# Experts: the low half of three in four routed blocks made on VectorE instead of GpSimd

## What was changed

The low half h_lo of a block is h_f - h_hi, one subtraction of 128x512 values. It was made by GpSimd for all 46 blocks of a chunk. Now GpSimd makes it for the two shared blocks and for every fourth routed block (13 of 46), and VectorE for the other 33; VectorE makes that of block j-1 after its two products of block j. The signal of the low half is split in two, and TensorE (before a down product) and VectorE (before it writes h_f again) wait for the one that belongs to the block. The subtraction of x2t's low half moves ahead of GpSimd's routed blocks.

```diff
@@ -44,6 +44,8 @@
 SE = 16
 SR = 128 // SE
 SB = EI // SR
+PL = RS + RR // RU
+VL = RB - PL
 NS = NE // SE
 
 
@@ -199,7 +201,8 @@
         s_g, s_u = sem("gate_ready"), sem("up_ready")
         s_rwe = sem("routing_expanded")
         s_sg, s_gup = sem("silu_ready"), sem("gate_times_up")
-        s_h, s_hh, s_hl = sem("hidden_ready"), sem("hidden_high"), sem("hidden_low")
+        s_h, s_hh, s_hl = sem("hidden_ready"), sem("hidden_high"), sem("hidden_low_by_pool")
+        s_hlv = sem("hidden_low_by_vector")
         s_d = sem("down_done")
         s_yc, s_yt, s_fin, s_out = sem("y_copied"), sem("y_transposed"), sem("output_made"), sem("output_stored")
 
@@ -245,6 +248,21 @@
         def after(c, use):
             return before(c, use) + 1
 
+
+        def by_pool(j):
+            return j < RS or (j - RS) % RU == RU - 1
+
+        def wait_low(eng, c, j):
+
+            if j < 0:
+                c, j = c - 1, j + RB
+            if isinstance(c, int) and c < 0:
+                return
+            done = sum(by_pool(i) == by_pool(j) for i in range(j + 1))
+            if by_pool(j):
+                eng.wait_ge(s_hl, c * PL + done)
+            else:
+                eng.wait_ge(s_hlv, c * VL + done)
 
         @block.sync
         def _(sp):
@@ -447,22 +465,15 @@
             low(0, 0)
             low(1, 1)
             deviation2(NC - 1)
-            for k in range(RU):
-                low(RS + k, k)
-                if k == 1:
-                    x2t_low(NC - 1)
-            with pool.Fori(1, RR // RU) as turn:
-                r = turn * RU
-                for k in range(RU):
-                    low(r + (RS + k), k)
+            x2t_low(NC - 1)
+            with pool.Fori(0, RR // RU) as turn:
+                low(turn * RU + (RS + RU - 1), RU - 1)
 
             with pool.Fori(1, NC) as c:
                 low(c * RB, 0)
                 low(c * RB + 1, 1)
                 with pool.Fori(0, RR // RU) as turn:
-                    r = turn * RU
-                    for k in range(RU):
-                        low(c * RB + r + (RS + k), k)
+                    low(c * RB + turn * RU + (RS + RU - 1), RU - 1)
 
 
         @block.scalar
@@ -872,9 +883,15 @@
                 dve.wait_ge(s_u, n + 1)
                 v.tensor_tensor(gu[:, k % 2, :], sg[:, k % 2, :], bank(2 + k % 2), ALU.mult).then_inc(s_gup, 1)
 
-            def hidden(n, k, routed):
+            def low(c, j, k):
+                n = c * RB + j
+                wait(dve, s_hh, n + 1)
+                wait(dve, s_d, n - 1)
+                v.tensor_tensor(h_lo[:, k % 2, :], h_f[:, k % 2, :], h_hi[:, k % 2, :], ALU.subtract).then_inc(s_hlv, 1)
+
+            def hidden(n, k, at, routed):
                 wait(dve, s_gup, n + 1)
-                wait(dve, s_hl, n - 1)
+                wait_low(dve, *at)
                 if routed is None:
                     v.tensor_copy(h_f[:, k % 2, :], gu[:, k % 2, :]).then_inc(s_h, 1)
                 else:
@@ -891,12 +908,14 @@
 
             def block(c, r):
                 gate_up(c * RB + (RS + r), r)
-                hidden(c * RB + (RS + r), r, (c, r))
+                hidden(c * RB + (RS + r), r, (c, r), (c, r))
+                if not by_pool(RS + r - 1):
+                    low(c, RS + r - 1, r + 1)
 
             def shared_blocks(c):
                 for k in range(RS):
                     gate_up(c * RB + k, k)
-                    hidden(c * RB + k, k, None)
+                    hidden(c * RB + k, k, (c, k - RS), None)
 
 
             shared_blocks(0)
@@ -1197,8 +1216,8 @@
                 t.matmul(bank(4 + q % 2), onehot_s[:, q, :], rwt[:, bass.ds(c * CT, CT)],
                          start=True, stop=True).then_inc(s_rwe, 1)
 
-            def down(n, k, block, start=False, stop=False):
-                wait(pe, s_hl, n + 1)
+            def down(c, j, k, block, start=False, stop=False):
+                wait_low(pe, c, j)
                 split_product(bank(6), bass.ds(2 * WC + block * 128, 128), h_hi[:, k % 2, :], h_lo[:, k % 2, :],
                               start, stop).then_inc(s_d, 1)
 
@@ -1216,7 +1235,7 @@
                     expand(c, r // SB + 1)
                 if r == 0:
                     wait(pe, s_yc, c)
-                down(n + r, r, RR + r if r < RS else r - RS, start=r == 0)
+                down(c, r, r, RR + r if r < RS else r - RS, start=r == 0)
 
 
             gate_and_up(0, 0, 0, RR)
@@ -1238,7 +1257,7 @@
             with pe.Fori(1, NC) as c:
                 for k in range(RS):
                     gate_and_up(c * RB + k, c, k, RR + k)
-                    down(c * RB + k - 2, k, RR - 2 + k, stop=k == 1)
+                    down(c, k - 2, k, RR - 2 + k, stop=k == 1)
                     if k == 0:
                         expand(c, 0)
                 for r in range(RR):
@@ -1246,7 +1265,7 @@
                 y_transpose(c - 1)
 
             for k in range(2):
-                down(NC * RB - 2 + k, k, RR - 2 + k, stop=k == 1)
+                down(NC, k - 2, k, RR - 2 + k, stop=k == 1)
             y_transpose(NC - 1)
 
 
```

## The program it belongs to

```python
def _mlp(x, gw, uw, dw):
    return jax.nn.silu(x @ gw.T) * (x @ uw.T) @ dw.T
...
rw = _route(x, gate_w, gate_bias)            # (tokens, 64), 8 of them not zero
expert_out = jax.vmap(lambda gw_, uw_, dw_: _mlp(x, gw_, uw_, dw_))(Wg, Wu, Wd)
routed = jnp.einsum('eth,te->th', expert_out, rw)
shared = _mlp(x, Sg, Su, Sd)
out = (routed + shared).reshape(B, S, H)
```

## Baseline

| | |
|---|---|
| median of 3 runs | 1125.15 us (1115.29 to 1131.98) |
| profiled execution | 1113.78 us, span 1112.0 us |
| PE busy over the span | 1041.8 us (94%) |
| DVE | 757.8 us (68%) |
| ACT | 608.8 us (55%) |
| POOL | 598.3 us (54%) |
| 365 to 385 us (first chunk of the experts) | PE 17.19, DVE 18.96, POOL 9.27 us busy of 20 |
| 385 to 405 us (first chunk of the experts) | PE 17.68, DVE 17.34, POOL 10.44 us busy of 20 |
| 700 to 800 us (a later stretch of the experts) | PE 99.53, DVE 68.52, ACT 55.58, POOL 56.96 us busy of 100, granted clock 1.00 |

### One profiled run, no edit

How to read it: one execution, slowest core, us unless ns; L and a number is a source line. 1 busy time by engine, 2 the same in 40 slices (tenths; PEclk the granted TensorE clock), 3 DMA queues, 4 the chain that set the end, 5 groups by cost and what they waited for, 6 DMA issues and landing times.

```text
span 1112.0 us, 25062 instructions
## 1 busy us (share of the span) xinstructions
PE 1041.8 (94%) x8112; PEld 492.1 (44%) x8112; DVE 757.8 (68%) x1424; ACT 608.8 (55%) x1085; POOL 598.3 (54%) x657
## 2 busy tenths in 40 slices
PE   5888988988997899999999999999999999999997
PEld 3555555555554333344444444344444444434443
DVE  2467767767677876666666766666676676666665
ACT  4555555555455545555555555555555555555554
POOL 6156456456413455555555555555555555555554
PEclk9999989989899999999999999999999999999999
DMA  4022121121000000000000000000000000000000
GB/s 128 11 65 56 52 62 53 50 62 53 14 3 1 1 1 1 1 1 1 10 0 0 9 0 0 0 9 0 0 9 0 0 0 9 0 0 9 0 0 19
DMA packets 22651, 19.21 MB, mean 17 GB/s; under 512 B 2001, under 2 KB 21457, under 8 KB 22609
## 3 DMA queue, kind: packets, MB, share of 16 engines
q1 hardware_dynamic: 22608, 18.65, 5.9%
HBM read 16.55 MB, written 2.10 MB: 17 GB/s over the span
## 4 chain that ended last, share of the span: by engine, by line
PE 61%; DVE 3%; ACT 2%; POOL 2%; issue 1%; POOLq 0%; DVEq 0%; ACTq 0%
PE ps L1182 21%; PE ps L1184 19%; PE ps L1183 19%; POOL k_st L444 2%; DVE p_s L873 1%; DVE p_s L879 1%; ACT q_st L638 1%; DVE p_s L884 1%; ACT p_s L633 0%; PE ps L1197 0%; PE ps L1209 0%; DVE score L751 0%; ACT L556 0%; DVE rwcat L812 0%; DVE top_b L766 0%
## 5 line engine op out<-in xcount | busy, mean ns | idle before, releaser
L444 POOL TENSOR_TENSOR k_st<-p_s,q_st 128x512 f16<-128x512 f32 x368 | 427.8, 1162 | 350.6 <-ACT q_st L638 264.3
L873 DVE TENSOR_TENSOR p_s<-p_s,ps 128x512 f32<-128x512 f32 x368 | 253.0, 688 | 216.3 <-PE ps L1184 205.7
L633 ACT ACTIVATE p_s<-ps 128x512 f32<-128x512 f32 x368 | 219.6, 597 | 329.8 <-PE ps L1184 329.8
L1182 PE MATMUL ps<-x2t_hi,w_hi 128*128 (+1 forms) x736 | 279.7, 380 | 2.3 <-ACT rwt L562 1.2
L1183 PE MATMUL ps<-x2t_lo,w_hi 128*128 (+1 forms) x736 | 279.7, 380 | 0.0
L1184 PE MATMUL ps<-x2t_hi,w_lo 128*128 (+1 forms) x736 | 279.6, 380 | 0.0
L884 DVE TENSOR_TENSOR p_s<-p_s,ps 128x512 f32<-128x512 f32 x352 | 241.8, 687 | 15.0 <-DVE p_s L873 0.2
L638 ACT ACTIVATE q_st<-p_s 128x512 f16<-128x512 f32 x368 | 228.8, 622 | 7.9 <-DVE p_s L884 7.6
L1182 PE MATMUL ps<-q_st,w_hi 128*128 128x512 f16 x368 | 142.0, 386 | 14.0 <-POOL k_st L444 13.9
L1184 PE MATMUL ps<-q_st,w_lo 128*128 128x512 f16 x368 | 139.6, 379 | 0.0
L1183 PE MATMUL ps<-k_st,w_hi 128*128 128x512 f16 x368 | 139.6, 379 | 0.0
(11 more groups left out here) (129 smaller groups left out, 1054.3 us busy)
## 6 DMA issues: line engine op xcount, KB each, us to landing
w_in<-w_all_dram SPq DMA_DIRECT2D x48, 184.0 KB, 2.3
x_in<-x_dram SPq DMA_DIRECT2D x8, 256.0 KB, 3.1
cnt<-ctx_dram SPq DMA_DIRECT2D x8, 256.0 KB, 2.8
m_in<-mask_dram SPq DMA_DIRECT2D x8, 256.0 KB, 2.9
out_dram<-xn SPq DMA_DIRECT2D x8, 256.0 KB, 2.3
sel_s<-sel_dram SPq DMA_DIRECT2D x1, 512.0 KB, 6.6
onehot_s<-onehot_dram SPq DMA_DIRECT2D x1, 128.0 KB, 6.4
cst<-consts_dram SPq DMA_DIRECT2D x1, 98.0 KB, 3.1
```

The source lines that it names most:

```text
L444: g.tensor_tensor(h_lo[:, k % 2, :], h_f[:, k % 2, :], h_hi[:, k % 2, :], ALU.subtract).then_inc(s_hl, 1)
L633: a.activation(sg[:, k % 2, :], bank(k % 2), ACT.Silu).then_inc(s_sg, 1)
L873: v.tensor_tensor(gu[:, k % 2, :], sg[:, k % 2, :], bank(2 + k % 2), ALU.mult).then_inc(s_gup, 1)
L1182: t.matmul(out, w_hi[:, w_at], a, start=start, stop=False)
```

## Forecast, written ahead of the run

A loop over two blocks, ending in GpSimd's subtraction, paces TensorE; the change adds 0.32 us 22 times per chunk: 49 us over seven chunks plus 14 for the first, 63 in all, about 1186; forecast 1185 us, range 1152 to 1212.

## On the chip

New time over old: 1.062, so slower.

The changed kernel takes 1185.6 us (median of 4 runs, 1182.3 to 1189.28) where the kernel before takes 1120.22 us (1114.33 to 1131.98): a ratio of 1.062, 95% interval 1.054 to 1.069. It is slower, by 65.4 us. The forecast was 1185 us.

What follows compares the result with a forecast made beforehand.

Steps and rivals of the forecast that it cites:

- a loop over two blocks: Routed experts: last up matmul to down product 2.32 us, on to the next last up matmul 1.73, together 4.05 us.
- load: VectorE's own work in the experts: 1.94 us per block, forecast to stay just below the new pace of 2.18.
- 22 loops per chunk: Every second routed block always carries a VectorE subtraction, so a chunk pays 22 times 0.32 us, 7.0 us.
- the forecast's sum: VectorE's second product ends at 703.24, subtraction adds 0.69, down product starts at about 703.98, 0.32 us later.
- The strongest way to the other side: VectorE's subtraction takes 0.35 us, not 0.69; time stays near 1125 us; chance within 2% 0.09, over 2% faster 0.04.

## Afterwards

### Why the prediction was right

**The main cause.** The low half of a block was moved to VectorE behind both of VectorE's products of the next block. So it comes 0.32 us later than from GpSimd, although the subtraction itself is faster there (684 ns against 1162), and the down product that needs it starts 2.64 us after the last up matmul instead of 2.32. Two blocks take 4.38 us instead of 4.05. These are single pairs of blocks; on average over the later chunks it is 2.66 us instead of 2.30, a step of 0.36 us. With only the order on VectorE changed, the subtraction between the two products, the kernel took 1134.2 us instead of 1185.6; a chunk after the first took 95.1 us against 101.3, and 93.7 in the kernel before.

**What set the pace.** The forecast said that TensorE, 99.53 us busy in 100, was nevertheless paced by a loop over two blocks that ends with the low half. That held. The changed kernel leaves TensorE's work alone and yet runs 417 matmuls in 100 us instead of 451, and TensorE's idle time before a down product, 14.0 us before, became 59.6 us. The kernel before shows the wait too: from a down product to the next last up matmul eight matmul starts take 1.73 us, 0.216 each, so the 18 matmuls of two blocks would take an estimated 3.9 us without a wait, and they took 4.05.

**The path, in part misread.** The forecast led the loop of the kernel before from the last up matmul through VectorE's products. The rows show another way there: last gate matmul (start 700.69 us), ScalarE's silu (701.10), ScalarE's high half of the block before (701.60), GpSimd's subtraction (702.44 to 703.61), down product (703.66). VectorE was not on it: its product for that high half had ended at 701.29, 0.31 us before the high half began (0.38 on average over the later chunks), and its second product of the next block began only at 702.55, after GpSimd had started. It is the change that put VectorE's two products on the path. The size is not hurt by this: the forecast compared where the subtraction ends on either engine (703.61 and an estimated 703.93), and the old path and the new one begin and end in TensorE's one queue.

**Why not load.** With the low half left on GpSimd and as many subtractions of the same size added to VectorE, for which nothing waited, the kernel took 1124.87 us, a ratio of 1.0035 (0.999 to 1.008), with VectorE busy 90.81 of 100 us in the later chunks. That is more than the 80.93 of the changed kernel.

**Which blocks count.** The forecast took 22 loops per chunk at 0.32 us, 7.0 us, since GpSimd's every fourth block relieves only the loop of the odd blocks. Measured: 7.6 us per chunk, as the step was 0.36 us on average and not 0.32. With all odd low halves on GpSimd and 22 of 33 left on VectorE, the 38 blocks in the middle of a chunk took 83.39 us against 83.34 with 33, and 76.51 in the kernel before. So the number of subtractions on VectorE is not what counts, as two loops would have it. That kernel as a whole took 1193.58 us. Its trace shows instructions loaded anew at each new chunk, and VectorE started the next turn of its loop 2.87 to 3.12 us after its last instruction instead of 0.60; that makes its chunks 1.9 us longer than those of the changed kernel.

**The size of the step.** In the pair of blocks that the forecast's sum is about, the step of 0.32 us came out by two errors that cancel. The subtraction starts 0.60 us after the second product's start and not 0.69, and the second product starts 0.82 us after the first and not 0.73. The second comes from the way the change waits: the wait for the low half, which either GpSimd or VectorE may have made, has a register operation of its own, which runs only after the first product has ended. With the two waits in the other order (1180.14 us) the register operation did run during the first product, but the wait for that product became an instruction of its own, and the distance fell to 0.79 us only. The duration of 0.69 us, estimated from a subtraction of 256 columns and from products of 512, measured 684 ns. The Trainium skill, VectorE: DVE Perf Modes, "The TRN2 errata", gives (N + 151) / 0.96 ns for an f32 addition of two tensors, 691 ns at 512 columns. The trace agrees within 1%.

**The first chunk.** Here the size was off: 14 us forecast, without a working, and 7.8 measured (108.5 to 116.3 us). The forecast weighed that 23 us of subtractions land on a VectorE that is nearly full; with the same number of subtractions added and nothing waiting for them, that chunk grew by 6.3 us only, so most of them found room. With the subtraction between the two products it grew by 3.2 us.

**Where luck came in.** That 1185 us lies within 1 us of the measured 1185.6 is luck. The forecast added 63 us to a median of three runs, 1125.15 us, which makes 1188 and not the "about 1186" that it gave; a fourth run brought that median to 1120.22. The first chunk was taken 6 us too long and the seven others 4 us too short in all (49 against 53). About 4 us of the 65.4 between the medians are not in the 61.2 that the experts carry, and no run here says what they are.

**The strongest way to the other side.** By the forecast's sum a subtraction of 0.35 us on VectorE would have left the pace alone. It took 0.68.

### What to carry to other kernels

A faster engine can give a later result when the work is queued behind other work on it: count from the event that starts the chain to the moment the consumer may go, through the engine's own order, and compare that with the slower engine that stood idle. Follow every step back to what released it: an operation that stands between two others in time need not be on the path. A share of 99% for TensorE did not mean that it had no wait: the start-to-start distance of its matmuls and the recurrence over the double buffers gave the pace, and gave the cost of a later chunk as 7.0 us where 7.6 were measured. Where a result must go to a busy engine, first try its place in that engine's order; here one place was worth 51 us.

### What the runs showed of the hardware

- Two VectorE products of 512 columns that depend on each other start 0.72 to 0.73 us apart when the wait sits on the second one, 0.79 to 0.80 us when the wait is an instruction of its own, and 0.81 to 0.82 us when it sits on a register operation between them. Independent neighbours start 0.60 to 0.61 us apart, though each is shown 0.69 us long.
- When VectorE turned to the next pass of a long loop, its next instruction started 0.60 us after the last one in the changed kernel, where no instruction packets moved at that time, and 2.87 to 3.12 us after it in the one kernel whose trace shows instruction packets of 8 KB in every pass (the one of 1193.58 us, with every second routed low half on GpSimd).
- VectorE's subtraction with both inputs in SBUF is held up by a GpSimd subtraction that is already running. In the kernel with 33 unused subtractions per chunk added to VectorE and all low halves on GpSimd (1124.87 us; timeline, 706 to 709 us):

```profile
706.76 1.16 POOL L444 TENSOR_TENSOR k_st<-p_s,q_st 128x512 f16<-128x512 f32 x1 [1.08 <-PE ps L1187]
...
707.47 1.00 DVE L896 TENSOR_TENSOR q_lo<-qf,q_hi 128x512 f16<-128x512 f32 x1
```

GpSimd runs from 706.76 to 707.92; VectorE's starts inside that time and ends 0.55 us after it. Alone the same form takes 684 ns. The products with one input in PSUM, which also ran beside GpSimd, kept their 0.67 to 0.69 us. The Trainium skill, SBUF — State Buffer, "Who interferes with whom", says that a VectorE instruction with two SBUF inputs contends with a GpSimd instruction that reads SBUF, and that one with at most one such input, outside the modes that use two ports, does not. The trace agrees on both points for subtractions and products.
- It also goes the other way round, when VectorE's instruction is the one that is already running. In the first chunk of the same kernel:

```profile
416.62 1.35 DVE L896 TENSOR_TENSOR q_lo<-qf,q_hi 128x512 f16<-128x512 f32 x1
...
417.58 1.40 POOL L444 TENSOR_TENSOR k_st<-p_s,q_st 128x512 f16<-128x512 f32 x1 [0.16 <-ACT q_st L638]
```

GpSimd's subtraction took 1.40 us instead of 1.16. This was rare: of VectorE's 263 added subtractions after 360 us, 255 started inside one of GpSimd's. GpSimd's subtraction also took 1.40 to 1.41 us once a chunk beside VectorE's copy, in the kernel before and in the changed one, where the copy had started 0.03 to 0.05 us ahead of it. In the changed kernel the two subtractions never meet, and VectorE's keep 684 ns.
